# Expert stage in 71 blocks of 256 pairs, with first-layer weights as the stationary operand, read from DRAM per block

## The chip, the cores and the metric

The kernel runs on one core of one Trainium2 chip. The metric is the device time of one execution, in microseconds (us), as the median of several executions. The engines are TensorE (PE; its weight loads are listed apart as PEld), VectorE (DVE), ScalarE (ACT), GpSimd (POOL) and SyncE (SP), which only issues transfers here. All engines run their own instruction lists and wait for one another on semaphores that the kernel sets by hand.

## What is computed

The input is x with 4 sequences of 2048 tokens of 256 channels (C). After a layer norm, two branches are added to x:

```python
xn = _layernorm(x, axis=-1)
x = x + attention(xn) + experts(xn)

# attention: linear attention with 16 heads of 16 channels
q = elu(xn @ Wq.T + bq) + 1;  k = elu(xn @ Wk.T + bk) + 1;  v = xn @ Wv.T + bv
kv = einsum('bthd,bthe->bhde', k, v)
out = einsum('bthd,bhde->bthe', q, kv) / clip(einsum('bthd,bhd->bth', q, k.sum(axis=1)), 1e-06)
attention = out @ Wo.T + bo

# experts: E = 8, D = 256, F = 512, each token goes to its TOP_K = 2 best experts
probs = softmax(xn @ Wg);  topw, topi = top_k(probs, 2);  topw = topw / sum(topw)
experts = sum over the two chosen e of topw_e * (relu(xn @ W1[e]) @ W2[e])
```

There are 8192 tokens, hence 16384 pairs of a token and an expert. All matrix products are made from float32 numbers split into a leading part (HI) and a rest (LO), and each product is three matmuls: HI by HI, HI by LO, LO by HI (`PASSES`, and `product`, which issues them).

## The kernel before

The kernel has four stages, and every engine passes through them in the order in which its code stands.

**Pass A** (tokens) goes over 16 groups of 512 tokens. SP loads a group (`load_x`), the group is normalized, turned, split and multiplied with the key, value and gate weights. SP stores the normalized rows (`store_rows`, into `xn_by_token`) and the turned, split form (`store_split`, into `xn_split`). On the side, ACT loads the raw expert weights in pieces (`load_ffn` into `wraw`) and POOL splits them (`split_ffn`): the first layer of all eight experts into the SBUF tile `w1s`, the second into `w2s`.

**The table** sorts the pairs by expert: DVE and PE build a table with a column for each block of 128 places. An expert's pairs fill whole blocks, the rest of its last block being padding, so there are `NB` = 136 blocks for any choice of experts. `expert_of` holds the expert of each block.

**The expert stage** goes over the 136 blocks. POOL fetches the 128 rows of a block with an indirect DMA (`gather`, into `xg`). PE turns them (`turn_gathered`, into `ps_x`), ACT writes the HI part of `xgs` (`leading_xg`) and DVE the LO part (`rest_of_xg`). In the first layer the turned tokens are stationary and 512 columns of `w1s` move (`first_layer`, `ps_h` with a row for each pair). ACT applies the relu (`relu_h` into `hr`), PE turns the result back in four pieces (`turn_hidden`, `ps_ht`), ACT and DVE split it (`leading_h`, `rest_of_h`, `hts`), and PE multiplies it with the second layer (`second_layer`, two blocks later: `LAYER_LAG`). DVE copies the result out of PSUM (`copy_y`, into `ys`) and POOL sends the 128 rows to their places in DRAM with another indirect DMA (`scatter`). The eight buffers of `xg`, `ys` and the indices (`RING` = 8) are used in turn. Before DVE may write the scatter's indices for a block (`stage_pair`), the scatter that last used that buffer must have landed, which is that of 8 blocks earlier:

```python
wait(dve, scattered[slot], 16 * fills(p, k))
nc.vector.tensor_scalar(pair_index[:, slot], pair_f[:, bass.ds(b, 1)], 0.0, None, ALU.add).then_inc(pair_staged, 1)
```

The blocks run in a loop of 8 blocks per turn (`STEP` = 8, `blocks`). After the first 8 blocks SP also loads what the last stage needs first (`kvb`, `xnb`).

**The query stage** computes the attention output, loads the two expert results of each token (`yb`), weighs them and stores the sum.

Of the kernel before, what the change touches and what calls it, by code (L numbers as in the profile page):

```python
# [22 lines left out]
ALU = mybir.AluOpType  # L23
# [8 lines left out]
P = 128  # L32
# [6 lines left out]
RING = 8  # L39
STEP = 8  # L40
LAYER_LAG = 2
# [7 lines left out]
def block_kernel(nc, x, wq, bq, wk, bk, wv, bv, wo, bo, wg, w1, w2, out):  # L49
# [11 lines left out]
    NB = PAIRS // P + E  # L61
    assert NB % STEP == 0 and GROUPS % 2 == 0 and GB == 4 and E == TOP
# [19 lines left out]
    kv_dram = nc.dram_tensor("kv_split", (B, P, 2, HALVES, KVW), F32, kind="Internal").ap()  # L82
    token_dram = nc.dram_tensor("xn_by_token", (B * T, C), F32, kind="Internal").ap()
    pair_dram = nc.dram_tensor("expert_out_by_pair", (PAIRS + NB * P, C), F32, kind="Internal").ap()
# [4 lines left out]
    with ctx:  # L89
# [20 lines left out]
        w1s = sb(we, "w1s", [P, 2, E, HALVES, F], F32R)  # L110
        w2s = sb(we, "w2s", [P, 2, E, FC, C], F32R)

        gather_f = sb(we, "gather_f", [P, NB])
        pair_f = sb(we, "pair_f", [P, NB])
        expert_of = sb(we, "expert_of", [P, NB], I32)
# [36 lines left out]
        wraw = sb(a, "wraw", [P, 2, F])  # L152
        head_mask = sb(a, "head_mask", [P, P])
# [31 lines left out]
        block_iota = sb(r, "block_iota", [P, NB])  # L185
        slot_iota = sb(r, "slot_iota", [P, NB])
        pair_number = sb(r, "pair_number", [P, TT, CHOICES])
        past_end = sb(r, "past_end", [P, NB, E - 1])
        expert_f = sb(r, "expert_f", [P, NB])
        row_hot = sb(r, "row_hot", [P, 2, CHOICES, TILES, P])  # L190
        col_vals = sb(r, "col_vals", [P, 2, CHOICES, TILES, NB])
        is_pad = sb(r, "is_pad", [P, NB])
        code_f = sb(r, "code_f", [P, NB])
        code_i = sb(r, "code_i", [P, NB], I32)
        token_i = sb(r, "token_i", [P, NB], I32)
        pad_f = sb(r, "pad_f", [P, NB])
# [3 lines left out]
        gather_index = sb(f, "gather_index", [P, RING, 1], U32)  # L200
        pair_index = sb(f, "pair_index", [P, RING, 1], U32)
# [26 lines left out]
        def psums(*shapes):  # L228
# [9 lines left out]
        ps_x, ps_h, ps_ht, ps_y = psums(  # L238
            ("ps_x", [P, 2, GT]), ("ps_h", [P, 2, F]), ("ps_ht", [P, 2, FC, P]), ("ps_y", [P, 2, GT]))
# [9 lines left out]
        ffn_raw, ffn_hi, ffn_split = [sem("ffn_raw0"), sem("ffn_raw1")], sem("ffn_hi"), sem("ffn_split")  # L249
        CONSTS, ROUTE_CONSTS, TABLE_CONSTS = 7, 4, 4  # L250
# [26 lines left out]
        h_ready, h_relu, h_turned, h_hi, h_split = (  # L277
            sem("h_ready"), sem("h_relu"), sem("h_turned"), sem("h_hi"), sem("h_split"))
# [42 lines left out]
        def blocks(eng, body):  # L321


            body(0, False)
            with eng.Fori(1, NB // STEP - 1) as p:
                body(p, False)
            body(NB // STEP - 1, True)

# [30 lines left out]
        def pass_a_ended(eng):  # L359
# [5 lines left out]
            eng.wait_ge(ffn_split, 4 * E)  # L365
            eng.wait_ge(g_share, B)
# [4 lines left out]
        def _(sp):  # L371
# [32 lines left out]
            def sequence(s, last):  # L404
                for j in range(GB):
# [10 lines left out]
            sequences(sp, sequence)  # L416
            store_kv(B - 1)
# [3 lines left out]

            sp.wait_ge(y_copied, STEP)

# [18 lines left out]
            load_xnb(1, 1)  # L442
# [4 lines left out]
            for s in scattered:  # L447
                sp.wait_ge(s, 16 * NB // RING)
# [993 lines left out]
```

## Time and profile before

| | |
|---|---|
| median of 3 runs | 946.2 us (945.3 to 946.74) |
| span of the profiled execution | 948.3 us |
| granted TensorE clock, mean over the span | 0.975 of full speed |
| PE busy | 841.9 us (89%) |
| DVE busy | 601.9 us (63%) |
| POOL busy | 515.5 us (54%) |
| ACT busy | 455.2 us (48%) |
| first matmul of the first layer to first matmul of the query stage | 271.44 to 771.42 us |

The profiled execution has no time of its own beside its span, which lies 2.1 us above the median of the timed ones. A busy share is a mean over stages that differ; PE's busy time overlaps between neighbouring matmuls, since their ends are modelled.

### The profile page before, as it was taken

To read this page: it belongs to the slowest core of one execution; us is meant where nothing else is said; L and a number is where in the kernel's file an instruction comes from. 1 tells how busy PE (TensorE), PEld (TensorE's weight loads), DVE (VectorE), ACT (ScalarE), POOL (GpSimd) and SP (SyncE) were. 2 spreads that over 40 slices of the span, in tenths; PEclk is the share of its full clock that TensorE was granted. 3 is DMA by queue.
4 is the path that set the end of the run, shared out by engine and by line. 5 is a ranking of instruction groups with operands and counts; after the bars stand their busy time and mean duration, and the time that the engine had idled before them with its cause. 6 is when DMAs were issued, how large, how long until landed. Compare 5 with 4: busy or idle time off the path is not lost.

```text
span 948.3 us, 21644 instructions
## 1 busy us (share of the span) xinstructions
PE 841.9 (89%) x5771; PEld 756.6 (80%) x5772; DVE 601.9 (63%) x1756; ACT 455.2 (48%) x998; POOL 515.5 (54%) x507
## 2 busy tenths in 40 slices
PE   3988888736659999999999999999999999999995
PEld 3988888635548888888888888888898878989884
DVE  4899999999934444444444444444444437888886
ACT  3665655436614343434333444343444457676762
POOL 2554445345545555555455555555555336887884
PEclk9999999959979999999999999999999999999998
DMA  7776676400012622222122222222222137888863
GB/s 234 250 267 246 241 279 230 163 23 1 1 55 79 256 72 70 71 72 74 65 73 72 72 75 69 72 72 72 72 72 72 50 130 284 327 316 324 315 233 143
DMA packets 39094, 134.33 MB, mean 142 GB/s; under 512 B 7440, under 2 KB 12944, under 8 KB 32912
## 3 DMA queue, kind: packets, MB, share of 16 engines
q1 hardware_dynamic: 19344, 89.80, 25.7%
q0 software_dynamic: 13056, 35.67, 11.7%
q10 hardware_dynamic: 6656, 8.39, 3.1%
q8 instruction: 19, 0.31, 0.1%
q14 instruction: 19, 0.16, 0.1%
HBM read 80.23 MB, written 53.61 MB: 141 GB/s over the span
## 4 chain that ended last, share of the span: by engine, by line
PE 78%; DVE 14%; issue 4%; ACT 1%; DMA 1%; DVEq 1%; POOL 0%; another core or an unknown queue 0%; SPq 0%; POOLq 0%; ACTq 0%
PE ps_y L1213 21%; PE ps_h L1213 20%; PE ps_ht L1325 6%; PE ps_n L1213 5%; PE ps_out L1213 4%; PE ps_z L1234 4%; PE ps_x L1308 4%; PE ps_z L1236 3%; PE ps_table L1296 3%; PE ps_q L1213 3%; DVE col_vals L1056 3%; DVE kt L868 2%; DVE xns L854 2%; PE ps_kv L1248 2%; PE ps_o L1384 1%
## 5 line engine op out<-in xcount | busy, mean ns | idle before, releaser
L1213 PE MATMUL ps_y<-w2s,hts 128*128 x1632 | 229.4, 289 | 0.1
L590 POOL DMA_INDIRECT expert_out_by_pair<-ys,pair_index x136 | 134.6, 990 | 172.7 <-issue 150.1
L1213 PE MATMUL ps_h<-w1s,xgs 128*128 x816 | 225.4, 411 | 2.8 <-DVE xgs L1104 1.2
L1213 PEld LDWEIGHTS ps_y<-w2s,hts 128*128 128x128 f32 x1632 | 204.3, 189 | 1.8 <-issue 0.3
L583 POOL DMA_INDIRECT xg<-xn_by_token,gather_index x136 | 132.2, 972 | 75.5 <-issue 60.7
L1213 PEld LDWEIGHTS ps_h<-w1s,xgs 128*128 128x128 f32 x816 | 144.2, 190 | 32.7 <-issue 7.3
L755 ACT CAST hts<-ps_ht 128x512 fp32r<-128x512 f32 x136 | 79.9, 587 | 186.8 <-PE ps_ht L1325 123.7
L1109 DVE TENSOR_TENSOR hts<-ps_ht,hts 128x512 fp32r<-128x512 f32 x136 | 94.1, 692 | 85.3 <-ACT hts L755 82.5
L1104 DVE TENSOR_TENSOR xgs<-ps_x,xgs 128x256 fp32r<-128x256 f32 x136 | 57.8, 425 | 133.7 <-ACT xgs L750 129.4
L745 ACT ACTIVATE hr<-ps_h 128x512 f32<-128x512 f32 x136 | 81.5, 599 | 108.8 <-PE ps_h L1213 95.5
L1234 PE MATMUL ps_z<-wkgs,xns 128*128 128x264 f32 x384 | 104.5, 307 | 8.0 <-DVE xns L854 8.0
L1236 PE MATMUL ps_z<-wvs,xns 128*128 128x256 f32 x384 | 98.4, 288 | 0.0
L1114 DVE COPY ys<-ps_y 128x256 f32<-128x256 f32 x136 | 57.8, 425 | 61.2 <-PE ps_y L1213 54.0
L1234 PEld LDWEIGHTS ps_z<-wkgs,xns 128*128 128x128 f32 x384 | 75.4, 196 | 10.8 <-issue 6.6
L1325 PE MATMUL ps_ht<-ident,hr 128*128 128x128 f32 x544 | 81.9, 273 | 0.8 <-issue 0.5
L1236 PEld LDWEIGHTS ps_z<-wvs,xns 128*128 128x128 f32 x384 | 75.9, 198 | 0.0
L1308 PEld LDWEIGHTS ps_x<-ident,xg 128*128 128x128 f32 x272 | 35.7, 141 | 40.1 <-issue 26.4
L1308 PE MATMUL ps_x<-ident,xg 128*128 128x128 f32 x272 | 53.0, 276 | 15.5 <-issue 8.4
L627 POOL TENSOR_TENSOR acc<-acc,xr 128x512 f32<-128x512 f32 x32 | 48.6, 1520 | 30.3 <-DVE acc L1173 30.3
L1325 PEld LDWEIGHTS ps_ht<-ident,hr 128*128 128x128 f32 x544 | 62.6, 140 | 1.7 <-ACT hr L745 1.0
L1296 PE MATMUL ps_table<-col_vals,row_hot 128*128 128x136 f32 x256 | 38.1, 304 | 27.9 <-DVE col_vals L1056 27.9
L1213 PE MATMUL ps_n<-kvb,qs 128*128 (+1 forms) x384 | 56.8, 297 | 6.1 <-DVE ao L1158 2.8
(152 smaller groups left out, 1408.2 us busy)
## 6 DMA issues: line engine op xcount, KB each, us to landing
xn_split<-xns SPq DMA_DIRECT2D x16, 1024.0 KB, 3.8
xnb<-xn_split SPq DMA_DIRECT2D x16, 1024.0 KB
yb<-expert_out_by_pair SPq DMA_DIRECT2D x16, 1024.0 KB, 5.2
xt<-in_L_attn_x SPq DMA_DIRECT2D x16, 512.0 KB, 4.9
xn_by_token<-xn SPq DMA_DIRECT2D x16, 512.0 KB, 3.7
wraw<-in_L_ffn_W ACTq DMA_DIRECT2D x32, 256.0 KB, 3.2
xr<-in_L_attn_x SPq DMA_DIRECT2D x16, 512.0 KB, 6.8
out<-acc SPq DMA_DIRECT2D x16, 512.0 KB, 6.1
```

What stands on the lines that cost most here:

```text
L583: pool.indirect_dma_start(xg[:, slot], None, token_dram, bass.IndirectOffsetOnAxis(ap=gather_index[:, slot], axis=0)).then_inc(gathered[sl ...
L590: pool.indirect_dma_start(pair_dram, bass.IndirectOffsetOnAxis(ap=pair_index[:, slot], axis=0), ys[:, slot], None).then_inc(scattered[slot ...
L745: nc.scalar.activation(hr[:, k], ps_h[:, k], ACT.Relu).then_inc(h_relu, 1)
L755: nc.scalar.copy(hts[:, k, HI], ps_ht[:, k]).then_inc(h_hi, 1)
L1104: nc.vector.tensor_tensor(xgs[:, k, LO].rearrange("p h n -> p (h n)"), ps_x[:, k, 0:C], xgs[:, k, HI].rearrange("p h n -> p (h n)").bitcas ...
L1109: nc.vector.tensor_tensor(hts[:, k, LO], ps_ht[:, k], hts[:, k, HI].bitcast(F32), ALU.subtract).then_inc(h_split, 1)
L1213: ins = nc.tensor.matmul(out, stationary(s_), moving(m_), start=first and i == 0, stop=last and i == len(PASSES) - 1)
L1234: nc.tensor.matmul(ps_z[:, t % 2, 0, 0:C + E], xns[:, slot, s_, h, cols], wkgs[:, m_, h, :], start=first, stop=last)
L1236: ins = nc.tensor.matmul(ps_z[:, t % 2, 1, 0:C], xns[:, slot, s_, h, cols], wvs[:, m_, h, :], start=first, stop=last)
L1296: nc.tensor.matmul(ps_table[:, 0:NB], row_hot[:, k, c, t], col_vals[:, k, c, t], start=is_zero(n) and t == 0, stop=last and t == TILES - 1 ...
L1308: ins = nc.tensor.transpose(ps_x[:, k % 2, h * P:(h + 1) * P], xg[:, slot, h * P:(h + 1) * P], ident[:, :])
L1325: ins = nc.tensor.transpose(ps_ht[:, k, f_], hr[:, k, f_ * P:(f_ + 1) * P], ident[:, :])
```

## The change

A block holds 256 pairs instead of 128, made of two sub-blocks (`SUB` = 2) that each have a gather and a scatter of 128 rows as before. There are at most 71 blocks, so 18176 rows with padding instead of 17408. The loop has two blocks per turn, two full turns stand ahead of it, and a single block behind it.

In the first layer the weights are stationary and the 256 turned tokens move, so that the hidden layer comes out of PSUM already turned: the transposes of `turn_hidden`, `relu_h` and the tile `hr` are gone, ACT's relu writes HI of `hts` and DVE's `rest_of_h` repeats the relu for LO. Since 256 pairs need more room in SBUF, `w1s` is gone: pass A stores each expert's split first layer in DRAM (`store_w1`, 1 MB each), and SP reads 1 MB for every block into one of two buffers (`load_w1`, `w1b`) as soon as the first layer of two blocks earlier has ended. There are two buffers of `xg`, `ys` and the indices in units of blocks, and the second layer runs one block later instead of two.

```diff
-RING = 8
-STEP = 8
-LAYER_LAG = 2
+BLOCK = 256
+SUB = BLOCK // P
+STEP = 2
+RING = SUB * STEP
...
-        w1s = sb(we, "w1s", [P, 2, E, HALVES, F], F32R)
+        w1p = sb(a, "w1p", [P, HALVES, 2, F], F32R)
...
-        xg = sb(f, "xg", [P, RING, C])
-        xgs = sb(f, "xgs", [P, 2, 2, HALVES, P], F32R)
-        hr = sb(f, "hr", [P, 2, F])
-        hts = sb(f, "hts", [P, 2, 2, FC, P], F32R)
-        ys = sb(f, "ys", [P, RING, C])
+        w1b = sb(f, "w1b", [P, 2, HALVES, 2, F], F32R)
+        xg = sb(f, "xg", [P, STEP, SUB, C])
+        xgs = sb(f, "xgs", [P, 2, 2, HALVES, BLOCK], F32R)
+        hts = sb(f, "hts", [P, 2, 2, FC, BLOCK], F32R)
+        ys = sb(f, "ys", [P, STEP, SUB, C])
...
+            def store_w1(n, e):
+                sp.wait_ge(ffn_split, 2 * (n + 1))
+                sp.dma_start(w1_dram[bass.ds(e, 1)].rearrange("a p h i f -> (a p) h i f"), w1p[:, :, :, :].bitcast(F32)
+                             ).then_inc(w1_stored, 16)
...
                     store_split(n + 1, (j + 1) % 2)
+                    if j % 2 == 1:
+                        store_w1(n - 1, 2 * s + j // 2)
...
-            sp.wait_ge(y_copied, STEP)
+            def load_w1(p, k):
+                b = STEP * p + k
+                e = sp.value_load(expert_of[0:1, bass.ds(b, 1)], min_val=0, max_val=E - 1)
+                wait(sp, h_ready, FU * (b - 1))
+                sp.dma_start(w1b[:, k].bitcast(F32), w1_dram[bass.ds(e, 1)].rearrange("a p h i f -> (a p) h i f")
+                             ).then_inc(w1_in[k], 16)
+
+            for k in range(STEP):
+                load_w1(0, k)
...
             load_xnb(0, 0)
             load_xnb(1, 1)
+
+            with sp.Fori(1, BLOCKS // STEP) as p:
+                for k in range(STEP):
+                    load_w1(p, k)
+            load_w1(BLOCKS // STEP, 0)
...
-            def scatter(b, slot):
+            def scatter(b, k):
                 pool.wait_ge(pair_staged, b + 1)
                 pool.wait_ge(y_copied, b + 1)
                 pool.sem_inc(pool_passed, 1)
-                pool.indirect_dma_start(pair_dram, bass.IndirectOffsetOnAxis(ap=pair_index[:, slot], axis=0), ys[:, slot], None
-                                        ).then_inc(scattered[slot], 16)
+                for s in range(SUB):
+                    pool.indirect_dma_start(pair_dram, bass.IndirectOffsetOnAxis(ap=pair_index[:, k, s:s + 1], axis=0),
+                                            ys[:, k, s], None).then_inc(scattered[SUB * k + s], 16)
...
             def stage_pair(p, k):
-                b, slot = STEP * p + k, k % RING
-                wait(dve, scattered[slot], 16 * fills(p, k))
-                nc.vector.tensor_scalar(pair_index[:, slot], pair_f[:, bass.ds(b, 1)], 0.0, None, ALU.add).then_inc(pair_staged, 1)
+                for s in range(SUB):
+                    wait(dve, scattered[SUB * k + s], 16 * p)
+                nc.vector.tensor_scalar(pair_index[:, k], pair_f[:, bass.ds(BLOCK // P * (STEP * p + k), SUB)], 0.0, None,
+                                        ALU.add).then_inc(pair_staged, 1)
...
+            def rest_of_h(b, k, u):
+                dve.wait_ge(h_hi, FU * b + u + 1)
+                nc.vector.scalar_tensor_tensor(out=hts[:, k, LO, 2 * u:2 * u + 2], in0=ps_h[:, k, u], scalar=0.0,
+                                               in1=hts[:, k, HI, 2 * u:2 * u + 2].bitcast(F32),
+                                               op0=ALU.max, op1=ALU.subtract).then_inc(h_split, 1)
...
-            def first_layer(b, k, e):
+            def first_layer(p, k):
+                b = STEP * p + k
                 pe.wait_ge(xg_split, b + 1)
-                wait(pe, h_relu, b - 1)
-                for h in range(HALVES):
-                    ins = product(ps_h[:, k], lambda i: xgs[:, k, i, h], lambda i: w1s[:, i, e, h, :], h == 0, h == HALVES - 1)
-                ins.then_inc(h_ready, 1)
+                pe.wait_ge(w1_in[k], 16 * (p + 1))
+                for u in range(FU):
+                    wait(pe, h_split, FU * (b - 2) + u + 1)
+                    for v in range(2):
+                        cols = slice((2 * u + v) * P, (2 * u + v + 1) * P)
+                        for h in range(HALVES):
+                            ins = product(ps_h[:, k, u, v], lambda i: w1b[:, k, h, i, cols], lambda i: xgs[:, k, i, h],
+                                          h == 0, h == HALVES - 1)
+                    ins.then_inc(h_ready, 1)
```

Here is DVE's list for one block inside the loop, first as it was (the second block of a turn; `scattered1` is the semaphore of the scatter that used buffer 1, eight blocks earlier):

```order
L1095 ISA [waits gathered1]
L1095 TENSOR_SCALAR gather_index<-gather_f 128x1
L1103 REGISTER_ALU
L1104 TENSOR_TENSOR xgs<-ps_x,xgs 128x256 [waits xg_hi]
L1114 COPY ys<-ps_y 128x256 [waits y_ready]
L1100 ISA [waits scattered1]
L1100 TENSOR_SCALAR pair_index<-pair_f 128x1
L1109 TENSOR_TENSOR hts<-ps_ht,hts 128x512 [waits h_hi]
```

and as it is (also the second block of a turn; `scattered2` and `scattered3` are the two scatters of two blocks earlier):

```order
L1116 ISA [waits gathered3,gathered2]
L1116 TENSOR_SCALAR gather_index<-gather_f 128x2
L1122 ISA [waits scattered3,scattered2]
L1122 TENSOR_SCALAR pair_index<-pair_f 128x2
L1130 REGISTER_ALU
L1131 SCALAR_TENSOR_TENSOR hts<-ps_h,hts 128x512 [waits h_hi]
L1130 REGISTER_ALU
L1131 SCALAR_TENSOR_TENSOR hts<-ps_h,hts 128x512 [waits h_hi]
L1126 REGISTER_ALU
L1127 TENSOR_TENSOR xgs<-ps_x,xgs 128x512 [waits xg_hi]
L1138 COPY ys<-ps_y 128x512 [waits y_ready]
```

The wait for the scatters moved from the end of a block's list to a place ahead of the split of the hidden layer and of the next block's tokens, and the copy of the second layer's result to the end.

POOL's list for one block of the loop, as it is (before, there was one gather and one scatter of 128 rows per block, and the scatter was that of two blocks earlier):

```order
L609 REGISTER_ALU
L613 DMA xg<-xn_by_token,gather_index 128x256 [waits gather_staged,xg_turned]
L613 DMA xg<-xn_by_token,gather_index 128x256
L618 REGISTER_ALU
L622 DMA expert_out_by_pair<-ys,pair_index 34560x256 [waits pair_staged,y_copied]
L622 DMA expert_out_by_pair<-ys,pair_index 34560x256
```

Both scatters of a block now wait for one copy, that of the block before the one that runs.

## Rows read from the trace of the kernel before

**Rows 1.** The page, part 2: the span in 40 equal slices.
```profile
PE   3988888736659999999999999999999999999995
PEclk9999999959979999999999999999999999999998
```
**Rows 2.** Chain that ended last, expert stage: start us, length us, what.
```profile
361.88 0.41 PE ps_x L1308 x2
...
369.46 1.44 PE ps_y L1213 x12
370.90 0.44 PE ps_ht L1325 x4
371.34 1.40 PE ps_h L1213 x6
372.74 0.22 PE ps_x L1308 x2
...
390.99 0.41 PE ps_x L1308 x2
```
**Rows 3.** Timeline, the expert stage's start and end: start us, length us, engine, line.
```profile
269.69 0.66 PE L1308 MATMUL ps_x<-ident,xg 128*128 128x128 f32 x2 [7.15 <-DMA xg<-xn_by_token,gather_index]
271.44 2.92 PE L1213 MATMUL ps_h<-w1s,xgs 128*128 x6 [1.09 <-DVE xgs L1104]
...
771.42 6.38 PE L1213 MATMUL ps_q<-xnb,wqs 128*128 128x512 f32 x24
```
**Rows 4.** Groups by line and form: busy us, mean ns of one | idle before.
```profile
L1109 DVE TENSOR_TENSOR hts<-ps_ht,hts 128x512 fp32r<-128x512 f32 x136 | 94.1, 692 | 85.3 <-ACT hts L755 82.5 <-issue 2.9
L1114 DVE COPY ys<-ps_y 128x256 f32<-128x256 f32 x136 | 57.8, 425 | 61.2 <-PE ps_y L1213 54.0 <-issue 7.1
L1100 DVE TENSOR_SCALAR pair_index<-pair_f 128x1 uint32 x120 | 17.3, 145 | 0.0
```
**Rows 5.** Timeline: POOL's first gathers, later a copy and its scatter.
```profile
266.51 1.20 POOL L583 DMA_INDIRECT xg<-xn_by_token,gather_index  x1 [7.71 <-DVE gather_index L1095]
268.02 0.95 POOL L583 DMA_INDIRECT xg<-xn_by_token,gather_index  x1 [0.30 <-issue]
269.27 0.95 POOL L583 DMA_INDIRECT xg<-xn_by_token,gather_index  x1 [0.30 <-issue]
...
502.56 0.42 DVE L1114 COPY ys<-ps_y 128x256 f32<-128x256 f32 x1 [0.34 <-PE ps_y L1213]
502.90 0.14 DVE L1100 TENSOR_SCALAR pair_index<-pair_f 128x1 uint32 x1
...
503.82 0.99 POOL L590 DMA_INDIRECT expert_out_by_pair<-ys,pair_index  x1 [0.94 <-issue]
```
**Rows 6.** Windows of 0.25 us: engines' busy us, then PEclk, DMA share, GB/s.
```profile
268.75:269.00 0.25, 0.00 (x0) 0.00 (x0) 0.00 (x0) 0.00 (x0) 0.21 (x1) 0.50 0.55 213
...
505.50:505.75 0.25, 0.25 (x5) 0.25 (x3) 0.21 (x1) 0.00 (x0) 0.25 (x1) 1.00 0.82 295
```
**Rows 7.** A transfer issued by SP, its first window, and a window of loads.
```profile
943.22 0.33 SPq L439 DMA_DIRECT2D out<-acc  x1
...
944.00:944.25 0.25, 0.00 (x0) 0.00 (x0) 0.00 (x0) 0.00 (x0) 0.00 (x0) 1.00 0.91 360
...
314.00:316.00 2.00, 2.00 (x18) 1.95 (x18) 0.91 (x3) 0.77 (x3) 1.20 (x2) 1.00 1.00 386
```
**Rows 8.** The tile wraw in pass A (256 KB a transfer).
```profile
DMA to landing us min/median/max: 2.4/3.2/4.9
```
**Rows 9.** Windows of the table stage and of the gap behind it.
```profile
213.80:250.00 36.20, 22.37 (x160) 19.85 (x160) 36.20 (x80) 23.32 (x40) 20.36 (x20) 1.00 0.00 0
...
266.00:271.40 5.40, 0.66 (x2) 0.29 (x2) 0.48 (x2) 0.37 (x1) 3.97 (x4) 0.50 0.23 69
```
**Rows 10.** Timeline in pass A: a load of tokens and its first use.
```profile
40.97 0.43 SPq L375 DMA_DIRECT2D xt<-in_L_attn_x  x1
...
47.51 1.07 DVE L830 BATCH_NORM_STATS2 stats<-xt 128x6 f32<-128x256 f32 x3
```

More of the change, by code:

```diff
@@ L529, in split_ffn @@
                 if n % 2 == 0:
-                    dst = [w1s[:, i, e, h] for i in (HI, LO)]
+                    wait(pool, w1_stored, 16 * e)
+                    dst = [w1p[:, h, i] for i in (HI, LO)]
                 else:
@@ L740, in _, with leading_h, step @@
             pass_a_ended(act)
-            def relu_h(b, k):
-                act.wait_ge(h_ready, b + 1)
-                wait(act, h_turned, b - 1)
-                nc.scalar.activation(hr[:, k], ps_h[:, k], ACT.Relu).then_inc(h_relu, 1)
             def leading_xg(b, k):
                 act.wait_ge(xg_turned, b + 1)
-                wait(act, h_ready, b - 1)
-                nc.scalar.copy(xgs[:, k, HI].rearrange("p h n -> p (h n)"), ps_x[:, k, 0:C]).then_inc(xg_hi, 1)
-            def leading_h(b, k):
-                act.wait_ge(h_turned, b + 1)
+                wait(act, h_ready, FU * (b - 1))
+                nc.scalar.copy(xgs[:, k, HI], ps_x[:, k]).then_inc(xg_hi, 1)
+            def leading_h(b, k, u):
+                act.wait_ge(h_ready, FU * b + u + 1)
                 wait(act, y_ready, b - 1)
-                nc.scalar.copy(hts[:, k, HI], ps_ht[:, k]).then_inc(h_hi, 1)
+                nc.scalar.activation(hts[:, k, HI, 2 * u:2 * u + 2], ps_h[:, k, u], ACT.Relu).then_inc(h_hi, 1)
             leading_xg(0, 0)
-            def step(p, last):
-                for k in range(STEP):
+            def step(p, count, last):
+                for k in range(count):
                     b = STEP * p + k
-                    relu_h(b, k % 2)
-                    if not (last and k == STEP - 1):
+                    for u in range(FU):
+                        leading_h(b, k, u)
+                    if not (last and count == 1):
                         leading_xg(b + 1, (k + 1) % 2)
-                    leading_h(b, k % 2)
             blocks(act, step)
@@ L1085, in _ @@
             pass_a_ended(dve)
[L1088 to L1090 removed]
             def stage_gather(p, k):
[L1093 to L1095 removed]
+                for s in range(SUB):
+                    wait(dve, gathered[SUB * k + s], 16 * p)
@@ L1122, in step @@
                     b = STEP * p + k
-                    ahead = k + RING
-                    if not (last and ahead >= STEP):
-                        stage_gather(p + ahead // STEP, ahead % STEP)
-                    if not (last and k == STEP - 1):
+                    if not last or (count == STEP and k == 0):
+                        stage_gather(p + 1, k)
+                    stage_pair(p, k)
+                    for u in range(FU):
+                        rest_of_h(b, k, u)
+                    if not (last and count == 1):
@@ L1127, in step @@
                         rest_of_xg(b + 1, (k + 1) % 2)
-                    if not is_zero(p) or k >= LAYER_LAG:
-                        copy_y(b - LAYER_LAG, (k - LAYER_LAG) % RING)
-                    stage_pair(p, k)
-                    rest_of_h(b, k % 2)
+                    if not is_zero(p) or k > 0:
+                        copy_y(b - 1, (k - 1) % STEP)
             blocks(dve, step)
-            for b in range(NB - LAYER_LAG, NB):
-                copy_y(b, b % RING)
+            copy_y(BLOCKS - 1, (BLOCKS - 1) % STEP)
@@ L1333, in second_layer, with step @@
                 ins.then_inc(y_ready, 1)
             turn_gathered(0, 0)
-            def step(p, last):
-                of = {0: expert(STEP * p)}
-                for k in range(STEP):
+            def step(p, count, last):
+                for k in range(count):
                     b = STEP * p + k
-                    first_layer(b, k % 2, of[k])
-                    if k < STEP - 1:
-                        of[k + 1] = expert(b + 1)
-                    if k < LAYER_LAG and not is_zero(p):
-                        of[k - LAYER_LAG] = expert(b - LAYER_LAG)
-                    if not (last and k == STEP - 1):
+                    first_layer(p, k)
+                    if not (last and count == 1):
```

170 lines of the change are left out of this document (83 added, 87 removed).

## The prediction

> **What bounds the kernel now.** I read the page's slices first: from the 13th to the 33rd slice PE is at 9 tenths or more and its clock is granted in full, so the expert stage, about half of the span, is PE's [rows 1]. Then the chain that ended last, for that stage. One block of 128 pairs is 1.44 us of second layer (12 matmuls), 0.44 of turning the hidden layer, 1.40 of first layer and 0.22 of turning the tokens, which is 3.50 us with no wait between [rows 2]. From one loop turn's first `ps_x` to the next one's, 361.88 to 390.99, are 29.11 us for 8 blocks [rows 2]: 1.1 us above 8 x 3.50, the loop's own cost in waiting for registers and restarting. The whole stage runs from 271.44 to 771.42, 500.0 us [rows 3]. DVE and POOL are busy under half of the time there and hide behind PE, with eight buffers between the scatters and whoever waits for them.
>
> **What PE gains.** The first layer becomes 24 matmuls that each move 256 columns over a stationary of 128 columns, the second layer's form, whose 12 take 1.44 us [rows 2]. So a block of 256 pairs costs 2.88 for the first layer, 2.88 for the second and 0.44 for four turns: 6.20 us, against 7.28 for two blocks now (29.11 / 4). The four turns of the hidden layer per block of 128 are all of the gain; moving 512 columns six times (1.40) or 256 columns twelve times (1.44) is the same. The loop turns over four times as often, and the second layer's address register is now read right in front of it, so I allow PE up to 0.7 us more, 6.2 to 6.9 us a block.
>
> **What it adds: a ring of two.** DVE's list decides here. In block b, it first waits until the two scatters of block b-2 have landed (`stage_pair`), and only then splits the two halves of the hidden layer, then the tokens of block b+1, then copies block b-1 out of PSUM. PE's first layer of b+1 needs those tokens. And the scatter of b-2 cannot start before its copy, which stands right behind the split of the tokens of b. So there is a closed loop that no buffer hides: copy, scatter, landing, split, split, split, copy, once per block. Before, the same wait looked eight blocks back, some 29 us. I price the loop link by link:
>
> - From the end of a copy to the start of its scatter on POOL: 503.82 - (502.56 + 0.42) = 0.84 us [rows 5].
> - The second of two indirect DMAs starts 269.27 - 268.02 = 1.25 us behind the first [rows 5].
> - From its start to its last bytes: the scatter at 503.82 moves its rows up to 505.75, 1.93 us [rows 5, 6].
> - From last bytes to the engine that waits: the first gather's burst is over at about 269.0 and PE starts at 269.69, 0.69 us [rows 3, 6]. No wait for a scatter shows in the trace, so I take the gather's figure for it.
> - On DVE: `pair_index` 0.145, three instructions on 128x512 at 0.69, and the copy, which goes from 128x256 (0.425) to 128x512 and so also to 0.69 [rows 4]; neighbours overlap by some 0.08 (the copy at 502.56 and the next at 502.90 [rows 5]), so 2.6 us together.
>
> The sum is 0.84 + 1.25 + 1.93 + 0.69 + 2.6 = 7.3 us a block with nothing in the way. ACT is not in it: its last relu follows the end of the first layer, 3.1 us behind the split of the tokens, and the scatter lands only at about 5.3. Nor is POOL's list: a block's two gathers stand behind its two scatters, and all four take some 5 us of 7.3.
>
> **The load of weights and what it meets.** SP issues the load for b+2 when the first layer of b ends. An SP transfer starts moving 0.8 us after its issue and loads run at about 386 GB/s [rows 7], so 1 MB takes 0.8 + 2.7 + 0.7 = 4.2 us, while its user comes two blocks later less one first layer, 11 us or more: hidden. But counted from the moment the tokens of b are split, it moves from 3.1 + 0.8 = 3.9 us on, and the second scatter's rows want the same 16 DMA engines from about 4.2. What that costs no row shows directly. The nearest are the loads of `wraw`, which share the engines with SP's transfers in pass A: 2.4 us at least, 3.2 in the median, 4.9 at most, for 256 KB [rows 8]. So 0.8 to 2.5 us are lost there, and a scatter has half the bytes: 0.4 to 1.25. I take 0.7, with 0 as the low end and 1.6 as the high one. That makes a block 8.0 us (7.3 to 8.9), and PE then waits more than 1 us per block for its tokens.
>
> The Trainium skill (DMA: Bandwidth & Descriptors, Anatomy of one DMA) prices a transfer issued by GpSimd at 2.0 us and its bytes over 436 GB/s, which is an estimate of 2.3 us for a scatter, where the rows give 1.93 + 0.69 = 2.6; by the page a block would be 7.7 us and the kernel 998 us. The measured rows decide here.
>
> **The ends of the stage.** From the moment at which the last block's tokens are split: the first layer to 3.1 us; meanwhile DVE waits for the scatter of block 68 until 0.6 + 0.84 + 1.25 + 1.93 + 0.69 = 5.3 and splits the hidden layer to 6.8; then the last second layer, 2.9 with restarting, to 9.7, and 0.2 to the queries: 9.9 us. The first load can be issued as early as the first gather at 266.51 [rows 5] and lands 4.2 us later, in time for 271.44, so I leave the start. Blocks 0 and 1 have no scatter to wait for (some 4 us less), but in their time SP also loads `kvb` and `xnb` through the same DMA engines; I set one against the other. The stage becomes 70 x 8.0 + 9.9 = 569.9 us, +69.9.
>
> **The rest.** Pass A stores 8 MB more, 2.7 us each, on SP's queue ahead of the next group's rows and tokens. A load of tokens now has 47.51 - 40.97 = 6.5 us to its first use [rows 10] and would need 0.8 + 1.4 + 0.7, behind 2.7 of weights and 1.4 of rows, 7.0: up to 0.5 us late eight times, 0 to 5 us, I take 2. The table gets 142 columns for 136; the 36.2 us of [rows 9], ten sixteenths of its work, grow by at most 4.4%, the whole by 2.6, and two later instructions over blocks shrink: +1. The query stage stays; the last scatter comes 1.25 us later behind work that PE does first anyway.
>
> **Sum.** 948.3 + 69.9 + 2 + 1 = 1021 us of span. The profiled execution's span is 2.1 us above the median of the timed ones, so I predict 1019 us. With 7.3 us a block it is 968, with 8.9 and a slow pass A 1085.
>
> **Rivals.**
> - *PE sets the pace, faster.* If a copy's scatter has landed within 3.5 to 4.2 us instead of the 4.7 counted, DVE's loop is shorter than PE's 6.2 to 6.9 and the ring is hidden. At 6.6 us the stage is 70 x 6.6 + 9 = 471, the kernel 948.3 - 29 + 3 - 2 = 920 us. For it: PE did all the waiting work of this stage before. Against: each of the four links is a row, and their sum would have to be 0.5 to 1.2 us too long. Chance 0.11.
> - *The weights crowd the scatters.* If a scatter loses the 2.5 us that the slowest `wraw` lost [rows 8], a block takes 9.8 us: +126, some 1145 us. For it: 1 MB per block in large pieces against 128 rows of 1 KB. Against: the median loss there is 0.8. Chance 0.10.
> - *PE's clock falls.* In the gap ahead of the stage, with PE idle for most of 5.4 us, the granted clock is 0.50, and after it the first layer takes 2.92 us for 1.40 [rows 2, 3, 9]. At 1.2 GHz a block would be 2 x 6.2 + 0.7 = 13.1 us and the kernel near 1382 us. Against: in the table stage PE works 22.4 of 36.2 us, in gaps of over 1 us between batches, at a granted clock of 1.00 (2.4 GHz) [rows 9], less than the 6.2 of 8.0 here. The Trainium skill (TensorE: Matmul & The Clock Gate, Loop structure matters more than you think) warns of this form, a loop whose matmuls wait for a transfer in each turn; the table stage speaks against it at this size of gap. Chance 0.02.
>
> **How the numbers follow.** The forecast (a ring of two that binds, 7.3 to 8.9 us a block) has 0.75; 0.02 are left for what I have not thought of. The range 968 to 1085 is that case's own, from its two bounds; with what the crowding case has just above 8.9 it holds about 8 in 10, and outside are PE's pace (below) and the rest of the crowding (above). A difference of under 0.2% can't be told from none here. Faster is PE's pace, 0.10, with 0.02 for a hit within 0.2% (PE at 6.9 us a block and a slow pass A come out even); all the rest, 0.88, is slower.
>
> **What the changed profile would show.** The transposes of the hidden layer gone and 24 matmuls of `ps_h` per block in about 2.9 us; DVE's longest idle time in front of `pair_index`, released by a DMA of `expert_out_by_pair`, some 4.7 to 5.5 us per block; PE idle over 1 us ahead of each block's `ps_h`, released by DVE's `xgs`; the blocks 8 us apart; the clock at 1.00 through the stage; `w1b` landing within some 4 to 6 us and PE never waiting for it. I am wrong if blocks follow at 6.2 to 6.9 us with DVE's wait short, if `w1b` releases PE, or if pass A grows by over 5 us.

## The result and the profile after

The changed kernel takes 1127.2 us (median of 4 runs, 1125.1 to 1129.6) against 945.75 us of the kernel before on the same chips: 1.193 times as long, interval 1.189 to 1.196. The prediction was 1019 us and at most 1085 us; the time is above that range. That it is slower, and slower through the ring, was foreseen; how much was not.

The profiled execution spans 1123.3 us, 175.0 us more than before. First the page of the changed kernel, the 40 slices of the span (tenths of PE's busy time, of the granted clock, of the DMA engines' busy share), for [rows 1]:

```profile
PE   4988884664868786878777787867868788999995
...
PEclk9999997897979888888889888889888889999998
DMA  6898783007545454444545353545544443888875
```

In the expert stage (11th to 34th slice) PE is now busy at 6 to 8 tenths instead of 9, and the granted clock is at 8 tenths in most slices: it is no longer at 2.4 GHz throughout. The stage, from the first `ps_h` to the first `ps_q`, is all of the loss: 271.05 to 946.93 us, 675.9 us against the 500.0 of [rows 3]. Pass A and the table end where they ended (271.05 against 271.44), and the query stage takes 176.4 us against 176.9. So a block costs (675.9 - 9.9) / 70 = 9.5 us, where I had taken 8.0.

The groups of the page say who waits (busy us, mean ns of one | idle time before it and who ended it):

```profile
L1236 PE MATMUL ps_h<-xgs,w1b 128*128 128x256 f32 x1704 | 279.8, 334 | 149.4 <-DVE xgs L1127 149.2
...
L1122 DVE TENSOR_SCALAR pair_index<-pair_f 128x2 uint32 (+1 forms) x71 | 12.0, 169 | 433.1 <-DMA expert_out_by_pair<-ys,pair_index 433.1
...
L1138 DVE COPY ys<-ps_y 128x512 f32<-128x512 f32 x71 | 48.8, 687 | 40.2 <-PE ps_y L1236 40.2
```

DVE waits 433.1 us for the landing of scatters in front of `pair_index`, where it waited for nothing before [rows 4], and PE waits 149.2 us for the tokens that DVE splits behind that wait. This is the ring of two, but its wait is 433.1 / 69 = 6.3 us per block and not 4.7 to 5.5. The copy, which is a link of the ring, waits besides: 40.2 us for PE's second layer. The timeline of the changed kernel shows why: the waits come in two sizes.

```profile
506.25 0.68 DVE L1138 COPY ys<-ps_y 128x512 f32<-128x512 f32 x1
506.47 4.45 PE L1236 MATMUL ps_h<-xgs,w1b 128*128 128x256 f32 x24 [4.91 <-DVE xgs L1127]
...
507.77 1.00 POOL L622 DMA_INDIRECT expert_out_by_pair<-ys,pair_index  x1 [5.91 <-issue]
509.07 0.99 POOL L622 DMA_INDIRECT expert_out_by_pair<-ys,pair_index  x1 [0.30 <-issue]
...
511.09 6.49 SPq L441 DMA_DIRECT2D w1b<-w_split  x2
...
511.71 0.17 DVE L1122 TENSOR_SCALAR pair_index<-pair_f 128x2 uint32 x1 [4.70 <-DMA expert_out_by_pair<-ys,pair_index]
...
514.00 3.07 PE L1236 MATMUL ps_h<-xgs,w1b 128*128 128x256 f32 x24
514.20 0.69 DVE L1138 COPY ys<-ps_y 128x512 f32<-128x512 f32 x1 [0.50 <-PE ps_y L1236]
...
515.73 1.00 POOL L622 DMA_INDIRECT expert_out_by_pair<-ys,pair_index  x1 [3.12 <-issue]
517.03 0.99 POOL L622 DMA_INDIRECT expert_out_by_pair<-ys,pair_index  x1 [0.30 <-issue]
517.24 0.34 SPq L441 DMA_DIRECT2D w1b<-w_split  x1
...
522.92 0.17 DVE L1122 TENSOR_SCALAR pair_index<-pair_f 128x2 uint32 x1 [7.95 <-DMA expert_out_by_pair<-ys,pair_index]
```

(The row at 511.09 joins two loads, the second of which is the one at 517.24.) From `pair_index` at 504.33 to 511.71 are 7.38 us: the 7.3 us that I had added up link by link, with a wait of 4.70. From 511.71 to 522.92 are 11.21 us, with a wait of 7.95. In the first of these blocks the load of weights is issued 2.02 us behind the second scatter, which has landed by 511.71. In the second the load is issued 0.21 us behind the second scatter, and that scatter's landing ends DVE's wait only 5.89 us after its start. What the DMA engines do then is told by their queues in windows of 1 us of the changed kernel, 518 to 523 us (queue: packets, MB, share of the 16 engines; q1 carries the loads, q0 the gathers and scatters; one row each for 518, 519 and 520, then two for 521 and one for 522):

```profile
q1 hardware_dynamic: 16, 0.13, 112.6%
...
q1 hardware_dynamic: 24, 0.20, 48.0%
...
q1 hardware_dynamic: 52, 0.43, 101.0%
...
q1 hardware_dynamic: 52, 0.29, 70.5%
q0 software_dynamic: 31, 0.11, 27.1%
...
q0 software_dynamic: 113, 0.28, 71.0%
```

From 518 to 521 only the load's packets pass. The scatter's queue moves nothing until the load has moved most of its 1 MB. So a scatter that the load catches does not share the engines with it, it comes after it. It is otherwise where the small transfer moves first: from 512.00 to 512.25 us only the gather's queue moves, the load issued at 511.09 follows, and then both queues move, 11 packets of the load and 15 of the gather in the window of 512 us, 30 and 24 in that of 513.

### The profile page after: what moved, and what is told of

Read it like the earlier page. It is cut to its first block and busy times, and to the rows that moved or that the text cites. A ratio compares the mean times of both kernels' runs of the same rounds, so it can differ in the third digit from the quotient of the medians.

```text
span 1123.3 us, 20891 instructions
## 1 busy us (share of the span) xinstructions
PE 866.7 (77%) x6198; PEld 825.4 (73%) x6200; DVE 566.1 (50%) x1502; ACT 376.3 (33%) x803; POOL 527.6 (47%) x519
## 5 line engine op out<-in xcount | busy, mean ns | idle before, releaser
L1236 PE MATMUL ps_h<-xgs,w1b 128*128 128x256 f32 x1704 | 279.8, 334 | 149.4 <-DVE xgs L1127 149.2
L1236 PEld LDWEIGHTS ps_h<-xgs,w1b 128*128 128x128 f32 x1704 | 267.8, 242 | 156.9 <-DVE hts L1131 143.9
L780 ACT ACTIVATE hts<-ps_h 128x512 fp32r<-128x512 f32 x142 | 84.9, 598 | 546.4 <-PE ps_h L1236 546.4
L1122 DVE TENSOR_SCALAR pair_index<-pair_f 128x2 uint32 (+1 forms) x71 | 12.0, 169 | 433.1 <-DMA expert_out_by_pair<-ys,pair_index 433.1
L1131 DVE SCALAR_TENSOR_TENSOR hts<-ps_h,hts 128x512 fp32r<-128x512 f32 x142 | 93.0, 687 | 8.6 <-ACT hts L780 7.9
L1138 DVE COPY ys<-ps_y 128x512 f32<-128x512 f32 x71 | 48.8, 687 | 40.2 <-PE ps_y L1236 40.2
L1319 PE MATMUL ps_table<-col_vals,row_hot 128*128 128x142 f32 x256 | 38.8, 309 | 27.5 <-DVE col_vals L1081 27.5
L1236 PEld LDWEIGHTS ps_n<-kvb,qs 128*128 128x128 f32 x384 | 50.3, 190 | 13.0 <-DVE ao L1181 10.4
L1081 DVE TENSOR_SCALAR col_vals<-col_iota,col_f,pair_number 128x142 f32<-128x142 f32 x128 | 59.3, 543 | 0.0
L1319 PEld LDWEIGHTS ps_table<-col_vals,row_hot 128*128 128x128 f32 x256 | 35.4, 203 | 31.2 <-DVE col_vals L1081 20.3
L1127 DVE TENSOR_TENSOR xgs<-ps_x,xgs 128x512 fp32r<-128x512 f32 x71 | 48.5, 683 | 11.5 <-ACT xgs L775 11.0
```

The costliest lines, as they stand in the source:

```text
L780: nc.scalar.activation(hts[:, k, HI, 2 * u:2 * u + 2], ps_h[:, k, u], ACT.Relu).then_inc(h_hi, 1)
L1081: nc.vector.tensor_scalar(col_vals[:, k, c, t], col_iota[:, :], col_f[:, c, bass.ds(TILES * g + t, 1)], pair_number[:, bass.ds(TILES * g + ...
L1131: nc.vector.scalar_tensor_tensor(out=hts[:, k, LO, 2 * u:2 * u + 2], in0=ps_h[:, k, u], scalar=0.0, in1=hts[:, k, HI, 2 * u:2 * u + 2].bit ...
L1138: nc.vector.tensor_copy(ys[:, k], ps_y[:, k]).then_inc(y_copied, 1)
L1236: ins = nc.tensor.matmul(out, stationary(s_), moving(m_), start=first and i == 0, stop=last and i == len(PASSES) - 1)
L1319: nc.tensor.matmul(ps_table[:, 0:COLS], row_hot[:, k, c, t], col_vals[:, k, c, t], start=is_zero(n) and t == 0, stop=last and t == TILES - ...
```

## The experiments

All are timed against the kernel before on the same chip; "block" is the time from the first `ps_h` to the first `ps_q`, less 9.9 us, divided by 70; "clock" is the granted clock, mean over the whole span.

| kernel | median us | ratio to before, interval | block us | clock |
|---|---|---|---|---|
| changed kernel | 1127.2 | 1.193 (1.189 to 1.196) | 9.51 | 0.905 |
| no loads | 983.6 | 1.041 (1.037 to 1.045) | 7.45 | 0.970 |
| loads wait for scatters | 1010.6 | 1.069 (1.065 to 1.073) | 7.85 | 0.971 |
| loads in four pieces | 1073.7 | 1.136 (1.130 to 1.141) | 8.75 | 0.924 |
| loads 1.1 us later | 996.0 | 1.053 (1.048 to 1.059) | 7.65 | 0.972 |
| half a second layer more | 1155.8 | 1.224 (1.218 to 1.230) | 9.94 | 0.940 |
| a second layer more | 1176.1 | 1.244 (1.238 to 1.250) | 10.24 | 0.970 |
| a third of a second layer less | 1026.5 | 1.084 (1.075 to 1.093) | 8.03 | 0.936 |
| late wait | 933.3 | 0.988 (0.984 to 0.993) | 6.77 | 0.976 |
| late wait, no loads | 902.0 | 0.954 (0.950 to 0.958) | 6.33 | 0.973 |
| late wait, early register | 909.2 | 0.963 (0.959 to 0.966) | 6.39 | 0.972 |

**No loads.** SP's loop of loads is taken out; only the first two stay, so 69 loads are left out and all blocks use the weights of the first two blocks.

```diff
-            with sp.Fori(1, BLOCKS // STEP) as p:
-                for k in range(STEP):
-                    load_w1(p, k)
-            load_w1(BLOCKS // STEP, 0)
...
-                pe.wait_ge(w1_in[k], 16 * (p + 1))
+                pe.wait_ge(w1_in[k], 16)
```

> Leaves out 69 of the 71 loads of first-layer weights: all blocks use the weights of the first two, so the output is not the reference's. Theory A (the scatters wait in the DMA engines behind the 1 MB load): no scatter lands later than 2.4 us after its issue, every block takes the 7.4 us of the undisturbed ones, the clock stays at 1.00, the kernel takes 1127 - 70 x (9.5 - 7.4) = some 980 us. Theory B (the scatters are late by themselves, two in a row into DRAM): blocks still alternate between 7.4 and 11.2 us, 1127 us. Theory C (PE's halved clock is the cause and the late scatter a consequence): still alternating, some 1100 us.

983.6 us: the loads cost 144 us although PE never waits for one. The chain of the ring stays, at its undisturbed price. Waits of the kernel without loads (us in total, times, longest):

```profile
DVE pair_index L1118 <- DMA expert_out_by_pair<-ys,pair_index: 329.6, 69, 6.9
PE ps_h L1232 <- DVE xgs L1123: 74.9, 67, 3.2
```

That is 4.8 us per wait, 4.70 in each block looked at around the middle, blocks 7.37 us apart, and a granted clock of 0.99 from 300 to 740 us, with gaps of mostly 1.0 to 1.5 us in PE's work.

**Loads wait for scatters.** Each load is issued only when the scatters in flight have landed; nothing is left out (the first turn of SP's loop is written out for that).

```diff
                 wait(sp, h_ready, FU * (b - 1))
+                if not (isinstance(p, int) and p < 2):
+                    for s in range(SUB):
+                        wait(sp, scattered[SUB * k + s], 16 * (p - 1))
                 sp.dma_start(w1b...
```

> All loads are kept, but each is issued only when the scatters that are in flight have landed, so later than in the changed kernel. Theory A: no meeting of load and scatter, blocks of 7.4 to 7.8 us, some 980 to 1010 us although the loads start later. Theory B: no change, 1127 us. If the loads' lateness matters (PE then waits for the weights): above 1127 us.

1010.6 us, DVE's wait 4.70 us again. All 71 MB are still loaded, so it is not their amount that costs 117 us of the 144. The other 27 us went to new places. From 300 to 740 us PE now waits 13.6 us in 30 times for a gather, which meets the load in the scatter's stead, and idles 34.6 us in 53 times in front of `ps_y`; without loads the same view has neither line.

**Loads in four pieces**, of 256 KB with rows of 2 KB, issued one behind the other.

```diff
-                sp.dma_start(w1b[:, k]..., w1_dram[e]...).then_inc(w1_in[k], 16)
+                for h in range(HALVES):
+                    for i in range(2):
+                        sp.dma_start(w1b[:, k, h, i]..., rows_e[:, h, i]).then_inc(w1_in[k], 16)
...
-                pe.wait_ge(w1_in[k], 16 * (p + 1))
+                pe.wait_ge(w1_in[k], 64 * (p + 1))
```

> Each load of 1 MB is issued as four loads of 256 KB with rows of 2 KB instead of one with rows of 8 KB; bytes and time of issue of the first piece are the same. If an engine takes turns between queues at the boundaries of transfers or of large rows, a scatter waits for at most a part of the load: its latest landing falls from 5.8 to 3 to 4 us, blocks take 7.4 to 8.5 us, 980 to 1060 us. If it is the shared bandwidth, or the scatter waits for all that was queued before it: no change, 1127 us within 2%.

1073.7 us, between the two: in the 29 blocks in which the first piece is issued 0.2 us behind the second scatter, that scatter ends DVE's wait 4.2 to 5.6 us after its start, 4.5 in the median, instead of 5.9. The pieces help, and don't cure.

**Late wait.** DVE stages the scatter's indices right ahead of the copy that feeds that scatter, not at the start of the block; the loads are as in the changed kernel.

```diff
-                    stage_pair(p, k)
                     for u in range(FU):
                         rest_of_h(b, k, u)
...
                     if not is_zero(p) or k > 0:
+                        stage_pair(p if k > 0 else p - 1, (k - 1) % STEP)
                         copy_y(b - 1, (k - 1) % STEP)
             blocks(dve, step)
+            stage_pair(BLOCKS // STEP, (BLOCKS - 1) % STEP)
             copy_y(...)
```

> Only DVE's order changes: a block's wait for the scatters and its pair_index move from the start of its own turn to just before its copy, one block later, so the closed loop has two blocks' time. Loads and scatters still meet. By the prediction's ring: the wait hides, PE sets the pace at 6.2 to 6.9 us a block, 70 x 6.6 + 9 = 471 us of stage, the kernel at 915 to 935 us, faster than before. If PE has limits of its own in the new form (its clock, the weights' arrival, the loop's cost at two blocks a turn): blocks above 7 us, 950 us or more.

933.3 us, 1.2% less than the kernel before. Its second scatters lead the load by 0.16 to 0.18 us in all of the nine blocks looked at in a row, and are caught: in the windows 513, 514 and 515 us, behind a load issued at 512.21, only the load's queue moves.

```profile
q1 hardware_dynamic: 16, 0.13, 111.7%
...
q1 hardware_dynamic: 24, 0.20, 53.2%
...
q1 hardware_dynamic: 56, 0.46, 108.4%
```

But DVE's splits no longer stand behind the wait. What PE still waited for from 300 to 740 us:

```profile
PE ps_y L1237 <- issue: 18.2, 36, 0.9
PE ps_y L1237 <- DVE hts L1131: 4.0, 6, 0.8
PE ps_x L1333 <- DMA xg<-xn_by_token,gather_index: 3.5, 6, 1.5
```

**Late wait, no loads**, the two edits together (69 loads left out as above).

> The late wait of e4_late_wait, and beside it only the first two loads of weights (69 loads left out; the blocks are computed with the weights of the first two blocks' experts). Theory A (the loads cost time only through the scatters whose landing DVE waits for): with the late wait that path is hidden, so leaving the loads out changes little: 920 to 930 us, against 933.3 with them, that is under 0.2 us per block. Theory B (the loads also cost time in other ways, on the gathers or on the matmuls' reading of the weights): over 0.3 us per block back, below 912 us.

902.0 us: my theory A was wrong here. With the ring hidden, the loads still cost 31 us. One place where they do is the `ps_y` line, which without them reads (same view, 300 to 720 us)

```profile
PE ps_y L1233 <- issue: 4.6, 9, 0.8
```

**Late wait, early register.** In the loop over blocks PE reads the second layer's expert register ahead of the first layer and not right in front of the second.

```diff
+                    if not is_zero(p) or k > 0:
+                        e = expert(b - 1)
                     first_layer(p, k)
...
-                        second_layer(b - 1, (k - 1) % STEP, expert(b - 1))
+                        second_layer(b - 1, (k - 1) % STEP, e)
```

> The late wait of e4_late_wait, and PE reads the register with the expert of the second layer ahead of the first layer of the same turn and not right in front of the second layer. If the idle time in front of ps_y (18.2 us in 36 waits, ended by nothing that the profile shows, in e4) is PE's wait for that register, it goes: 915 to 925 us. If the read only stalls somewhere else in the turn: 930 to 936 us, and the idle time stands in front of ps_h.

909.2 us, 35 us less than the kernel before in that session (944.3), the fastest version that does all the work. From 300 to 720 us one line is left for PE:

```profile
PE ps_x L1333 <- DMA xg<-xn_by_token,gather_index: 3.9, 7, 1.2
```

So the idle time in front of `ps_y` was the read of that register, and 24 us came back with it. Not all of them are the loads' doing, since 9 such waits stand in the late wait without loads too. Why there are more of them while loads run, I did not test.

**Why every second block?** The granted clock in windows of the changed kernel (the columns are busy us and count of PE, PEld, DVE, ACT and POOL, then the clock, DMA share and GB/s) suggests an answer:

```profile
508.00:508.50 0.50, 0.50 (x4) 0.50 (x4) 0.00 (x0) 0.00 (x0) 0.50 (x1) 0.50 0.00 0
516.00:516.50 0.50, 0.50 (x6) 0.50 (x6) 0.00 (x0) 0.34 (x1) 0.50 (x1) 1.00 0.25 98
```

After 4.91 us of idle PE the clock is granted at 0.50 (1.2 GHz) and the first layer takes 4.45 us, after none it is at 1.00 (2.4 GHz) and takes 3.07. In the whole kernel 34 of the 71 first layers ran wholly or partly at 0.50 and took 4.3 to 5.5 us; the others took 3.0 to 3.1. The load follows the first layer's end, so in the cold block shown it comes 1.4 us later. Is it the clock that spares each second block? To keep the clock up I gave PE idle work: sub-blocks of the second layer are multiplied twice, which changes no result.

```diff
-                for s in range(SUB):
+                for s in (0, 1, 1):
```

> The changed kernel with half of each second layer done twice: 12 matmuls more per block, 1.44 us, in time in which PE mostly idles. It changes no result. Theory A (the blocks alternate because the long wait lets PE's clock fall, a slow first layer then puts the load off until the scatters have landed): with the shorter idle time the clock stays at 1.00, every first layer takes 3.1 us, every load meets its scatters, and all blocks are like the slow ones, 11.2 us apart: the stage near 70 x 11.2 + 10 = 794 us, the kernel near 1240 us, far more than the 0.5 us per undisturbed block that the extra matmuls can cost. Theory B (the ring alternates of itself, and the clock only follows): still 8 us and 11.2 us in turn, 1130 to 1160 us. If the clock falls all the same in the 3.5 us that are left, the run tells nothing of it: alternation and 1130 to 1160 us, with 0.50 in every second first layer.

1155.8 us. The clock fell all the same (0.50 from 507.2 to 510.4 us, behind a gap of 3.46 us), so this run decides nothing. The next one takes `(0, 0, 1, 1)`, 24 matmuls more.

> The changed kernel with each second layer done twice: 24 matmuls more per block, 2.9 us, which changes no result and leaves PE some 2 us of idle time in an 11.2 us block. Theory A (without the low clock every load meets its scatters): the granted clock stays at 1.00, all first layers take 3.1 us, all blocks are 11.2 us apart, DVE waits 8 us in each: 70 x 11.2 + 10 = 794 us of stage and some 1240 us. Theory B (the ring alternates of itself): 9.4 us, which is PE's own time, and 11.2 us in turn: 70 x 10.3 + 10 = 731 us of stage and some 1178 us.

1176.1 us, theory B's figure. The clock is granted in full in 63 of the 71 first layers (1.00 in the window below, 0.98 from 300 to 900 us), and the waits alternate still. Rows of this kernel's timeline from 503 to 521 us:

```profile
504.13 0.69 DVE L1138 COPY ys<-ps_y 128x512 f32<-128x512 f32 x1 [1.96 <-PE ps_y L1236]
...
506.96 0.99 POOL L622 DMA_INDIRECT expert_out_by_pair<-ys,pair_index  x1 [0.30 <-issue]
...
512.85 0.17 DVE L1122 TENSOR_SCALAR pair_index<-pair_f 128x2 uint32 x1 [7.95 <-DMA expert_out_by_pair<-ys,pair_index]
...
514.76 0.68 DVE L1138 COPY ys<-ps_y 128x512 f32<-128x512 f32 x1
...
517.58 0.99 POOL L622 DMA_INDIRECT expert_out_by_pair<-ys,pair_index  x1 [0.30 <-issue]
...
520.30 0.17 DVE L1122 TENSOR_SCALAR pair_index<-pair_f 128x2 uint32 x1 [4.79 <-DMA expert_out_by_pair<-ys,pair_index]
```

and a window around them:

```profile
500.00:540.00 40.00, 35.91 (x302) 35.51 (x301) 10.87 (x24) 6.70 (x12) 15.55 (x16) 1.00 0.43 155
```

Here the loads are issued at 507.14 and 518.39, 0.18 and 0.81 us behind the second scatter. The difference is the copy: after a short wait PE is still at the second layer when DVE reaches the copy, so the copy (and its scatters) start 0.2 us after the next first layer; after a long wait the copy needs no waiting and starts 0.3 us ahead of it. That half microsecond decides. So the alternation needs no fall of the clock where something else, here the added matmuls, makes the copy late.

**Loads 1.1 us later**, by a fixed delay and not by the scatters: SP also waits until ACT has written the leading tokens of the next block (for that the first turn of SP's loop is written out).

```diff
                 wait(sp, h_ready, FU * (b - 1))
+                wait(sp, xg_hi, b)
```

> The changed kernel, with each load of weights issued not when the first layer of the block before has ended but when ACT has then also written the leading tokens of the next block, some 1.1 us later: a fixed delay, no waiting for scatters. Theory A (the loads cost time because they start before the scatters have landed; a slow first layer, which puts the load off by 1.4 us, is what spares every second block): with the delay the scatters land ahead of the load in every block, DVE waits 4.7 us each time, blocks follow at 7.4 to 7.8 us and the kernel takes 980 to 1015 us. Theory B (1 MB per block costs its time wherever it starts, or the ring alternates of itself): DVE's waits still come in two sizes and the kernel stays above 1090 us.

996.0 us, with the loads 1.3 to 2.2 us behind the second scatter and waits of 4.70 to 4.72 us in the 15 blocks looked at in a row. 1.1 us of delay saves 131 us.

**A third of a second layer less**, to see whether PE's lateness keeps the alternation going: only two of the three passes of each second layer's products are done, so the rest of the hidden layer is not multiplied.

```diff
-                        ins = product(ps_y[:, k, s], ...)
+                        for i, (s_, m_) in enumerate(PASSES[:2]):
+                            ins = nc.tensor.matmul(ps_y[:, k, s], ...)
```

> The changed kernel with the third of each second layer's matmuls that multiplies the rest of the hidden layer left out (8 of 24 per block, 0.96 us); loads, scatters and gathers are as they were. The alternation by theory C: after a long wait PE starts late and at the low clock, so the next copy has to wait for its second layer and comes 0.4 to 0.5 us later against the first layer; so the scatters come only 0.2 us ahead of the load and lose to it, which makes the next long wait. With PE 1 us shorter the copy is no longer late, the scatters lead the load by 0.8 us or more in every block and land in 2.4 us: DVE waits 4.7 us each time, blocks follow at 7.4 us, and the kernel takes 980 to 1000 us, over 130 us saved by 1 us of PE per block. The rival: the load meets the scatters whatever PE does, or the clock alone puts every second load off: long and short waits go on in turn, PE being off the path only the cold blocks shrink a little, and the kernel stays between 1090 and 1130 us.

1026.5 us: 101 us saved by 0.96 us of PE per block, but not the 130 expected. The copies wait for PE only three times now, and the loads come mostly 0.7 or 0.8 us behind the second scatter, which is at the edge. By how much did the second scatter lead the load, and how long after its own start did it end DVE's wait? In each of the two traces 66 of the 69 waits have a load behind their second scatter (in one the load came first, and the last two have none):

| load behind second scatter | changed kernel: blocks, landing | a third less: blocks, landing |
|---|---|---|
| 0.2 us | 31: 5.8 to 6.1 us | none |
| 0.5 to 0.6 us | 1: 5.6 us | 3: 5.0 to 6.1 us |
| 0.7 to 0.8 us | 1: 3.8 us | 39: 2.7 to 5.7 us |
| 1.7 to 3.2 us | 33: 2.5 to 2.7 us | 24: 2.6 to 3.8 us |

In the changed kernel the copy had waited 0.5 us or more in all the 31 blocks of the first row (0.5 to 1.5 us), and in none of the 33 of the last. Its one block at 0.7 us is telling: there the clock stayed at 1.00 behind a gap of 3.58 us, the first layer at 774.09 took 3.14 us, and the load that followed it was not put off far enough, DVE waited 5.90 us. So the loop is closed: a copy late behind PE puts the scatters 0.2 us ahead of the load, the load goes first, DVE waits 8 us, PE idles and its clock falls, its slow first layer puts the next load off by 1.2 us or more and spares the next scatters, but also makes PE's second layer late for the next copy. The last link, slow first layer to late copy, is read from the rows of the changed kernel; no run took the low clock alone out of it.

## Why the prediction was wrong

**The ring of two was right**, and so was its price with nothing in the way: 7.3 us predicted, 7.37 measured. So was what PE would gain: 6.2 to 6.9 us predicted, 6.33 to 6.77 measured in the three kernels whose ring is hidden. The rival "PE sets the pace" was not the case here; its 6.6 us a block and 920 us are what the late wait brings about (6.77 and 933). Without loads the ring itself costs 983.6 - 902.0 = 82 us.

**The step that failed** is the second scatter's loss to the load: "I take 0.7, with 0 as the low end and 1.6 as the high one". It was mis-sized, and it is not one size. Measured it is nothing when the scatter leads by 1.7 us or more (with one wait of 3.8 - 2.6 = 1.2 us), and 5.9 - 2.6 = 3.3 us when it leads by 0.2. I had placed both transfers within 0.3 us of one another, and had priced that as a loss in proportion to the scatter's bytes, from the `wraw` loads in [rows 8]. The queues' windows show no proportion: the scatter waits for most of the load. In the mean of all blocks DVE's wait is longer by (433.1 - 69 x 4.70) / 70 = 1.6 us than in the kernel without loads, which is the high end of what I had allowed.

**A second term, put at nothing,** carries the time beyond the range: the copy. I had it follow the split of the tokens at once, but DVE idles 40.2 us ahead of it until PE's second layer is done, 0.6 us a block. The ring's 7.4, 1.6 and 0.6 make up the 9.5 us measured (unrounded 7.37 + 1.55 + 0.57). The two come together: in all the 31 blocks in which the scatter led by 0.2 us the copy was late, by 0.5 to 1.5 us. They take 11.2 to 12.8 us, 11.9 in the mean, and the 33 with a lead of 1.7 us or more take 7.4.

The rival "the weights crowd the scatters" named the mechanism with a chance of 0.10 and 9.8 us a block, taking one loss of 2.5 us in each block; measured are 3.3 us and a late copy in about every second block, 9.5 us in the mean. That its 1145 us lie only 18 us above the time is in part luck.

The Trainium skill (DMA: Bandwidth & Descriptors, Queues, rings and completion order) says that a DMA engine takes turns between its queues and drains a whole packet, typically of some 9 to 17 descriptors, before it switches. The windows from 518 to 521 us show no turn inside the load: 92 of its packets, as the profile counts them, with none of the scatter's between them. With the load in four pieces both queues do move in one window (538 to 539 us: 129 packets of the loads, 36 of the other queue). The 1 MB load has 144 of the profile's packets (16 + 24 + 52 + 52), which would be 9 for each of 16 engines, so both would agree with the page if an engine's share of one transfer counted as one of its packets; no run here shows whether it does.

**PE's clock falls** was given 0.02 and did happen in part, as a consequence: behind gaps of 2.3 to 5.1 us, which the ring does not make at 8 us a block. At gaps of mostly 1.0 to 1.5 us, such as I had foreseen, the clock stayed up, as the kernel without loads shows (0.99). Its price is not the 1.2 to 2.5 us by which a cold first layer is longer, since PE is not the bound there, but the lateness of the second layer behind it: where that first layer took 4.3 to 4.6 us the copy waited 0.5 to 0.7 us, where it took 5.3 to 5.5 us the copy waited 1.3 to 1.5, and this keeps the alternation going.

**Small terms.** Pass A and the table were predicted +3 us and came out at -0.4, within what those stages vary from run to run (271 to 274 us in the profiles here). The ends of the stage were not separately measured. Two slips changed nothing: POOL was not busy under half of the stage before but 254.9 of 490 us (280 to 770 us), and the 1382 us of the rival on the clock are 1019 + 70 x (13.1 - 8.0) = 1376 by its own terms.

## What to carry over

When a ring's landing wait stands ahead of work that others need, move that wait to the instruction that needs the buffer: one line of DVE's order turned 19% slower into 1% faster here. Price two transfers that meet by who starts first and what is in front of whom, not by a share; if the order is decided within half a microsecond, take both outcomes as cases, and reckon with a kernel that alternates between them, as this one does. Give each wait inside the ring a term of its own, also that for an engine with idle time: it still matters by its phase, as 1 us less work on PE per block saved 1.4.

## What the runs showed of the hardware that I had not expected

- An indirect scatter of 128 KB whose issue leads that of a 1 MB load by 0.2 us ends the wait for it 5.8 to 6.1 us after its start (31 blocks of the changed kernel); at 0.7 to 0.8 us it is mixed (2.7 to 5.7 us in 39 blocks with a third of a second layer less), and from 1.7 us on it is 2.5 to 2.7 us in all but one of 57 blocks of both. In the windows from 518 to 521 us, the load's first three, none of the scatter's queue moved.
- With the same load in four transfers of 256 KB the caught scatter ended its wait after 4.2 to 5.6 us (29 blocks).
- PE's read of a register from SBUF ahead of the second layer idled it by 0.5 us each, 36 times in 440 us of the late wait's stage, and 9 times in 420 us without loads.
- The granted clock did not go by the last gap in PE's work alone. With a second layer more, gaps of 1.7 to 2.1 us mostly left it at 1.00, but seven of 1.9 to 2.1 us were followed by a first layer at 0.63 or 0.64 in the mean; with half a second layer more, one gap of 3.49 us left it at 1.00 and one of 3.46 us was followed by 0.50.
